# Second attention of a two-layer transformer: values weighed in two groups at the end of the same head, other batches' work moved ahead of either group

## The chip, the core and the metric

The kernel runs on one core of one Trainium2 chip. The metric is the device time of one execution in microseconds (us). The engines of the core run side by side, each through its own queue in program order: TensorE (PE: matmuls, and PEld: its weight loads), VectorE (DVE), ScalarE (ACT), GpSimd (POOL) and SyncE (SP), which issues most DMAs.

## The reference: what is computed

The input x has the shape (4, 1024, 256) in float32. The reference is two layers, each an attention and a feed-forward part with a residual and a layer norm after either. The change lies in the attention of the second layer:

```
k = x @ Wk;  v = x @ Wv                          # one key and value head of 32 columns
q = jnp.einsum('btc,qcd->bqtd', x, Wq)           # 8 query heads of 32 columns
wei = jnp.einsum('bqtd,bsd->bqts', q, k) * scale # causal mask, then softmax over s
out = jnp.einsum('bqts,bsd->btqd', softmax(wei), v).reshape(b, t, -1)
x = layernorm(x + out @ Wp + bp)
```

So there are 4 batches of 8 heads, 32 heads in all, and in each a causal 1024 by 1024 matrix of weights. All of the second attention is in the function `heads_phase`. A mixture of experts runs before it and a gated feed-forward part after it; the change touches neither.

## The kernel before

`heads_phase` walks over the 32 heads in the order n = 8 b + h (batch b, head h). The 1024 positions are 8 tiles of 128. Everything that an engine does in a head is written out by hand, one program for each engine, and counted semaphores tie the programs together.

For a head n, TensorE does the following. `scores_T(n, m)` makes the transposed scores of head n, the 36 blocks of 128 by 128 that the causal mask leaves, as nine chunks m = 0 to 8 of 512 columns (line 1660, with the mask added at line 1664). Each chunk goes to one of two PSUM banks ST, and ScalarE takes it away with an exponential (line 1768) into the SBUF tile prob. So chunk m can be started when the exponential of chunk m - 2 is done. `row(n + 1, i)` makes row tile i of the scores of the next head (line 1635, mask at line 1637), only so that VectorE can take the largest score of each row (line 1938). These go to the PSUM buffers S, of which there are two, each of two banks. `transpose_max(n + 1)` turns the eight columns of maxima into rows (line 1645), VectorE splits them into a high and a low part (lines 1947 and 1949), and SP sends them by DMA into the matrix of queries, where `scores_T` of the next head finds them. `weigh(n, first, last)` multiplies the exponentials by the values for key tiles first to last (lines 1680 and 1684, two halves of the array at a time, 64 columns each) and adds up in a PSUM bank O. ScalarE copies O out (line 1777, `copy_out`), and DMAs carry it on.

The S buffers serve all other work too. A list `SLOT` gives each use of S its number, in the order in which TensorE issues them; the use with number s takes buffer s % 2 and waits until VectorE has released use s - 2. The other work (the extras below) is: `turned(b, k)`, eight transposes of the input of batch b (line 1589); `queries(b, g)` and `keys(b)`, twelve matmuls of 512 columns each (lines 1563 to 1565); `values(b)`, eight transposes (line 1619); and `project_out(b, p)`, eight matmuls of 256 columns for a quarter of the output of a batch (line 1695). What comes out of `turned`, `queries` and `keys` is rounded on ScalarE first (`turned_high` line 1781, `queries_high` line 1785, `keys_high` lines 1790 and 1791), and VectorE then takes the remainder (`turned_low` line 1913, `queries_low` line 1918, `keys_low` line 1926), which releases S. VectorE alone ends `values` (line 1931) and `project_out` (`output`, line 1977).

Before the change, the order on TensorE in one head is: chunk 0, row 7, chunk 1, `weigh(n - 1, 4, 7)` (what is left of the head before), chunk 2, row 6, a first extra, chunk 3, row 5, chunk 4, row 4, a second extra, chunk 5, rows 3 and 2, chunk 6, rows 1 and 0, chunk 7, `transpose_max(n + 1)`, `weigh(n, 0, 1)`, chunk 8, `weigh(n, 2, 3)`. The extras stand in head 0 (`queries` of the same batch, second half), heads 1 and 2 (four `project_out` of the batch before), head 5 (two `turned`), head 6 (`queries`, `keys`) and head 7 (`values`), the last three for the next batch. The other heads have none; such a head is called plain below.

VectorE follows TensorE: eight row maxima, the two parts of the transposed maxima, then work of other batches: `residual` in heads 0 to 3 (lines 1896 to 1898), `statistics_x2` in head 3 (lines 1859 to 1863), `output_stats` (line 1983), `statistics_x3` in head 6, `invert` (line 1958), `normalise` (line 1967), and last `compare` (line 1990), a check of weights that belongs to a later part. ScalarE does the nine exponentials and between them `copy_out`, `check` (line 1810) and, in head 4, eight `normalise_x2` (line 1796), which make the input that `turned` reads. SP serves, for each head: a load for `check`, four DMAs that carry the copied O away (`unstage`), three that lay out the queries of head n + 2 (`stack`) and two for the maxima (`max_in`).

```
def weigh(n, first, last):
    ...
    upto = at[last + 1] if last + 1 < NT else len(blocks)
    pe.wait_ge(ex, PRIMED + NB * n + -(-upto // PER))
```

The last line says which exponentials a group of values waits for: `weigh(n, 0, 1)` for the first four of the nine, and any group that goes up to key tile 7 for all nine.

## Time and profile before

| | |
|---|---|
| three runs | 2201.72, 2203.27 and 2209.92 us, median 2203.27 us |
| the profiled execution | 2209.06 us, of it 2207.4 us from the first to the last instruction (the span) |
| TensorE matmul, weight load | 1867.1 us (85% of the span), 1506.1 us (68%) |
| VectorE, ScalarE, GpSimd | 1188.3 us (54%), 665.9 us (30%), 373.0 us (17%) |
| mean granted clock of TensorE | 0.916 of full speed |

Busy times count an engine's own work, not its waits. The granted clock has two levels, 1.00 (2.4 GHz) and 0.50 (1.2 GHz); a value between them is a mean over a stretch. Lines (L1660) are those of the kernel before. A head is counted here from the start of its first exponential to the start of the next head's first exponential; the first of the 32 begins at 916.46 us and the last at 1426.72 us of the span. The tiles of this part begin with m (mST is ST, mS is S, mO is O).

### The profile page before, as it was taken

Reading aid. Unit: us, or ns where it says so; the run is one execution under the profiler, and the core shown is the slowest. Engines: PE = TensorE matmul, PEld = TensorE weight load, DVE = VectorE, ACT = ScalarE, POOL = GpSimd, SP = SyncE. Lnnn points to the kernel's source line nnn. Section 1 sums busy time; section 2 is a strip of 40 time slices with the busy share of each in tenths; the row PEclk is TensorE's granted clock in tenths of the full one; section 3 lists DMA queues with packets and bytes.
Section 4 is the critical chain, followed back from the end, with each engine's and each line's share of the span. In section 5 each row is a group of like instructions: output and inputs, shape, how many; then the busy total and the mean of one; then the engine's idle time right before and its main releaser. Section 6 shows DMA issues by size and latency. Waiting matters only on the chain. (4 is left out here: it accounts for less than half of the span.)

```text
span 2207.4 us, 32001 instructions
## 1 busy us (share of the span) xinstructions
PE 1867.1 (85%) x10886; PEld 1506.1 (68%) x10887; DVE 1188.3 (54%) x2753; ACT 665.9 (30%) x1166; POOL 373.0 (17%) x312
## 2 busy tenths in 40 slices
PE   5888727888998993798989989927999999999996
PEld 4778617888988993555555555526778878878885
DVE  2566625666666756474666755623445445455353
ACT  2323212222222231253444443515222132122121
POOL 0032242222221103313040010001011011011010
PEclk9989858999999996799989999968999999999998
DMA  4112133221222212333243223225100000000000
GB/s 153 58 57 91 46 112 121 79 74 44 75 78 74 76 43 89 92 83 100 61 117 84 67 46 82 71 78 171 45 10 10 10 20 10 10 19 10 10 10 11
DMA packets 80398, 137.82 MB, mean 62 GB/s; under 512 B 10928, under 2 KB 60464, under 8 KB 78640
## 3 DMA queue, kind: packets, MB, share of 16 engines
q1 hardware_dynamic: 60768, 87.95, 13.8%
q0 software_dynamic: 9472, 38.97, 5.3%
q10 hardware_dynamic: 10064, 9.70, 1.2%
q8 instruction: 52, 0.85, 0.2%
q14 instruction: 42, 0.34, 0.1%
HBM read 84.68 MB, written 34.73 MB: 54 GB/s over the span
## 5 line engine op out<-in xcount | busy, mean ns | idle before, releaser
L1248 ACT ACTIVATE eh<-epsH,ebias 128x256 f32<-128x256 f32 x288 | 137.0, 476 | 407.5 <-PE epsH L1212 353.8
L192 PE MATMUL fmm<-fha,fh 128*128 128x512 f32 x1024 | 245.5, 400 | 11.7 <-ACT fh L287 6.2
L1938 DVE TENSOR_REDUCE mnmax<-mS 128x1 f32<-128x1024 f32 (+7 forms) x256 | 186.8, 755 | 114.9 <-PE mS L1637 111.4
L1768 ACT ACTIVATE mprob<-mST 128x512 f32<-128x512 f32 x288 | 171.7, 597 | 246.6 <-PE mST L1664 189.3
L192 PE MATMUL fmm<-fhb,fh 128*128 128x512 f32 x1024 | 242.1, 396 | 1.7 <-ACT fh L287 1.7
L192 PEld LDWEIGHTS fmm<-fha,fh 128*128 128x128 f32 x1024 | 193.1, 190 | 64.0 <-ACT fh L287 6.6
L192 PEld LDWEIGHTS fmm<-fhb,fh 128*128 128x128 f32 x1024 | 191.6, 188 | 48.2 <-ACT fh L287 2.2
L327 ACT ACTIVATE fg<-fmm,fscl 128x512 f32<-128x512 f32 x128 | 88.4, 690 | 385.8 <-PE fmm L192 385.8
L277 POOL TENSOR_TENSOR fha<-fg,fha 128x512 fp32r<-128x512 f32 x64 | 82.6, 1291 | 591.7 <-ACT fha L297 591.7
L1660 PE MATMUL mST<-mq_rows,mk_rows 128*128 128x256 f32 (+3 forms) x480 | 161.6, 392 | 7.0 <-DMA mq_rows<-mnmT_lo 3.4
L1273 DVE TENSOR_TENSOR eh_lo<-eh,eh_hi 128x256 fp32r<-128x256 f32 x288 | 157.3, 546 | 9.9
L1635 PE MATMUL mS<-mk_rows,mq_rows 96*128 96x512 f32 (+3 forms) x384 | 135.1, 409 | 32.0 <-DVE mq_lo L1918 9.3
L1684 PE MATMUL mO<-mprob,mv 128*64 128x256 f32 (+3 forms) x448 | 159.1, 486 | 0.0
L1680 PE MATMUL mO<-mprob,mv 128*64 128x384 f32 (+3 forms) x512 | 158.4, 445 | 0.0
L1660 PEld LDWEIGHTS mST<-mq_rows,mk_rows 128*128 128x128 f32 x480 | 92.1, 205 | 64.4 <-issue 44.8
L1271 DVE CAST eh_hi<-eh 128x256 fp32r<-128x256 f32 x288 | 108.8, 378 | 46.9 <-ACT eh L1248 46.2
L192 PE MATMUL fmm<-fxT,fw 128*128 128x512 f32 x512 | 123.6, 402 | 4.9 <-ACT fw L287 4.9
L1224 PE MATMUL epsY<-first_expert,eh_hi 128*128 128x256 f32 x576 | 114.1, 295 | 12.1 <-DVE eh_lo L1273 11.8
L1212 PE MATMUL epsH<-exT_hi,first_expert 128*128 128x256 f32 x576 | 110.7, 291 | 12.9 <-issue 10.8
L192 PEld LDWEIGHTS fmm<-fxT,fw 128*128 128x128 f32 x512 | 97.6, 192 | 28.6 <-ACT fw L287 5.3
L398 DVE CAST fha<-fg 128x512 fp32r<-128x512 f32 x64 | 27.4, 427 | 163.9 <-ACT fg L327 163.9
L398 DVE CAST fhb<-fg 128x512 fp32r<-128x512 f32 x64 | 27.3, 427 | 150.0 <-ACT fg L327 150.0
(280 smaller groups left out, 4039.9 us busy)
## 6 DMA issues: line engine op xcount, KB each, us to landing
first_expert<-expert_weights_dram POOLq DMA_DIRECT2D x8, 2048.0 KB, 8.1
mchecked<-ffn_weights_dram SPq DMA_DIRECT2D x32, 352.0 KB, 3.1
fstaged<-ffn_weights_dram SPq DMA_DIRECT2D x20, 512.0 KB, 3.8
ex<-slots_dram SPq DMA_DIRECT2D x37, 256.0 KB, 2.7
results_dram<-ey ACTq DMA_DIRECT2D x37, 256.0 KB, 2.1
mq_rows<-mq_hi SPq DMA_DIRECT2D x64, 128.0 KB, 2.3
axs<-xT_dram SPq DMA_DIRECT2D x4, 1024.0 KB, 6.6
axin<-x_dram SPq DMA_DIRECT2D x4, 1024.0 KB, 6.0
```

Source lines behind the costliest of these rows:

```text
L192: last = nc.tensor.matmul(ps, w, rhs[q][:, k, :], start=(k == 0 and q == 0), stop=(k == K - 1 and q == parts - 1))
L1212: last = nc.tensor.matmul(psH[m % 4][:], w1(w[b], k, m), v[:, k, :], start=(k == 0 and n == 0), stop=(k == KD - 1 and n == 2))
L1224: last = nc.tensor.matmul(psY[n][:], v[:, k, n * P:(n + 1) * P], w2(w[b], k), start=(k == 0 and q == 0), stop=(k == KF - 1 and q == 2))
L1248: nc.scalar.activation(h[:, m % 4], psH[m % 4][:], ACT.Relu, bias=bias[:, b, m:m + 1]).then_inc(h_act, 1)
L1271: nc.vector.tensor_copy(h_hi[:, m], h[:, m % 4]).then_inc(h_hi_done, 1)
L1273: nc.vector.tensor_tensor(h_lo[:, m], h[:, m % 4], h_hi[:, m], ALU.subtract).then_inc(h_done, 1)
L1635: nc.tensor.matmul(s[:, c:c1], q_rows[n % QB][:3 * HD, tile(PLACE[i])], k_rows[b % 2][:3 * HD, c:c1], start=True, stop=True)
L1660: last = nc.tensor.matmul(s[:, c:c + len(places) * P], k_rows[b % 2][:, tile(t)], q_rows[n % QB][:, places[0] * P:(places[-1] + 1) * P], s ...
L1680: nc.tensor.matmul(O[n % 2][:2 * HD, a:], v1[b % 2][:, t, :], prob[n % 2][:, c:c + width], start=(t == 0), stop=True, skip_group_check=(t ...
L1684: nc.tensor.matmul(O[n % 2][2 * HD:, :width], v1[b % 2][:, t, :], prob[n % 2][:, c:c + width], start=(t == 0), stop=True, skip_group_check ...
L1768: nc.scalar.activation(prob[n % 2][:, m * BANK:(m + 1) * BANK], ST[(NB * n + m) % 2][:], ACT.Exp).then_inc(ex, 1)
L1938: nc.vector.tensor_reduce(nmax[n % 2][:, PLACE[i]:PLACE[i] + 1], s[:, :(i + 1) * P], X, ALU.max, negate=True).then_inc(s_free, 1)
```

## The change

Values are weighed in two groups, `weigh(n, 0, 1)` and `weigh(n, 2, 7)`, both at the end of head n; nothing of a head is left for the next one. The chunks and the rows alternate one by one. The extras are moved out of that part: `first_extra` stands after `transpose_max(n + 1)`, ahead of the first group, and `second_extra` after chunk 8, ahead of the second group. The extras are also spread anew over the heads, the second half of `queries` to the batch before, `project_out` to heads 2 and 3, one `turned` to head 4. The programs of ScalarE and VectorE follow the same two functions, and some of their other work moves to other places. The diff, cut to what the text speaks of (the new SLOT order is built from the same two functions):

```diff
+    def first_extra(b, h):
+
+        if b == 0 and h == 0:
+            return ("queries", 0, 1)
+        if b and h in (2, 3):
+            return ("out", b - 1, 2 * h - 4)
+        if b + 1 < batches:
+            return {4: ("turned", b + 1, 0), 5: ("turned", b + 1, 1), 6: ("keys", b + 1), 7: ("values", b + 1)}.get(h)
+
+    def second_extra(b, h):
+
+        if b and h in (2, 3):
+            return ("out", b - 1, 2 * h - 3)
+        if b + 1 < batches:
+            return {5: ("queries", b + 1, 0), 6: ("queries", b + 1, 1)}.get(h)
...
             for n in range(TOTAL):
                 b, h = divmod(n, HEADS)
                 scores_T(n, 0)
                 row(n + 1, 7)
                 scores_T(n, 1)
-                if n:
-                    weigh(n - 1, 4, 7)
+                row(n + 1, 6)
                 scores_T(n, 2)
-                row(n + 1, 6)
-                if h == 0:
-                    queries(b, 1)
...
+                row(n + 1, 5)
                 scores_T(n, 3)
-                row(n + 1, 5)
+                row(n + 1, 4)
                 scores_T(n, 4)
-                row(n + 1, 4)
...
+                row(n + 1, 3)
                 scores_T(n, 5)
-                row(n + 1, 3)
                 row(n + 1, 2)
+                row(n + 1, 1)
                 scores_T(n, 6)
-                row(n + 1, 1)
                 row(n + 1, 0)
                 scores_T(n, 7)
                 transpose_max(n + 1)
+                extra(first_extra(b, h))
                 weigh(n, 0, 1)
                 scores_T(n, 8)
-                weigh(n, 2, 3)
-            weigh(TOTAL - 1, 4, 7)
+                extra(second_extra(b, h))
+                weigh(n, 2, 7)
...
                 for m in range(NB):
                     exponential(n, m)
-                    if more and h == 4 and m < NT:
+                    if more and h == 4 and m < 7:
                         normalise_x2(b + 1, m)
+                        if m == 6:
+                            normalise_x2(b + 1, 7)
...
-                    if m == 3 and n:
+                    if m == 1 and n:
                         copy_out(n - 1)
...
-                    if m == 6:
+                    if m == 5:
                         check(n)
+                    if m == 7:
+                        extra(first_extra(b, h))
+                    if m == 8:
+                        extra(second_extra(b, h))
...
-                row_max(n + 1, 7)
-                if b and h == 1:
-                    for piece in range(len(OUT_PAIRS)):
-                        normalise(b - 1, 1, piece)
...
-                for i in (3, 2, 1, 0):
+                for i in reversed(range(NT)):
                     row_max(n + 1, i)
                 max_rows(n + 1)
                 if b and h == 0:
                     invert(b - 1, 1)
-                if h == 4:
-                    invert(b, 0)
-                if h == 5:
+                if b and h == 1:
                     for piece in range(len(OUT_PAIRS)):
-                        normalise(b, 0, piece)
+                        normalise(b - 1, 1, piece)
                 if more and h < 4:
                     residual(b + 1, 2 * h)
                     residual(b + 1, 2 * h + 1)
-                if more and h == 3:
-                    statistics_x2(b + 1)
+                if h == 4:
+                    invert(b, 0)
+                if b and h == 4:
+                    output_stats(b - 1, 0, NT // 2)
...
+                if h == 7:
+                    for piece in range(len(OUT_PAIRS)):
+                        normalise(b, 0, piece)
+                extra(first_extra(b, h))
+                extra(second_extra(b, h))
+                if more and h == 3:
+                    statistics_x2(b + 1)
                 compare(n)
```

On VectorE, `output_stats` moves from heads 3 and 4 to heads 4 and 5.

## Rows read from the trace of the kernel before

**Rows 1.** Windows: us, busy us (instructions) of each engine, granted clock, DMA share, GB/s
```profile
916.46:1426.72 510.26, 467.62 (x2569) 277.49 (x2568) 320.84 (x673) 231.44 (x400) 69.05 (x91) 0.94 0.31 78
959.62:972.29 12.67, 12.33 (x75) 6.96 (x75) 10.03 (x27) 6.33 (x11) 0.00 (x0) 1.00 0.30 70
1004.16:1030.44 26.28, 22.15 (x99) 13.68 (x99) 9.61 (x14) 9.17 (x15) 9.66 (x13) 0.81 0.37 109
1247.48:1266.00 18.52, 16.43 (x75) 9.28 (x75) 12.90 (x35) 10.10 (x20) 2.51 (x5) 0.72 0.30 79
```

**Rows 2.** Timeline of TensorE, batch 0 head 6: a stall behind an extra
```profile
1012.41 0.56 PE L1635 MATMUL mS<-mk_rows,mq_rows 96*128 96x512 f32 x2 [1.32 <-DVE mq_lo L1918]
```

**Rows 3.** Timeline of TensorE, one plain head: start, us, line, what, count, idle before
```profile
959.01 0.50 PE L1660 MATMUL mST<-mq_rows,mk_rows 128*128 128x512 f32 x1
...
960.39 0.43 PE L1680 MATMUL mO<-mprob,mv 128*64 128x256 f32 x1
...
961.62 0.50 PE L1660 MATMUL mST<-mq_rows,mk_rows 128*128 128x512 f32 x1
...
967.43 0.27 PE L1645 MATMUL mS<-mident,mnmax 128*8 128x128 f32 x1 [0.18 <-DVE mnmax L1938]
967.63 0.64 PE L1680 MATMUL mO<-mprob,mv 128*64 128x512 f32 x1
...
969.50 0.33 PE L1660 MATMUL mST<-mq_rows,mk_rows 128*128 128x128 f32 x1
...
970.25 0.54 PE L1680 MATMUL mO<-mprob,mv 128*64 128x384 f32 x1
...
971.69 0.49 PE L1660 MATMUL mST<-mq_rows,mk_rows 128*128 128x512 f32 x1
```

**Rows 4.** Timeline of VectorE in the same head and the next
```profile
960.21 1.22 DVE L1938 TENSOR_REDUCE mnmax<-mS 128x1 f32<-128x1024 f32 x1 [1.03 <-PE mS L1637]
...
971.10 0.64 DVE L1859 BATCH_NORM_AGGREGATE mmv<-mstA 128x2 f32<-128x6 f32 x8
...
975.42 5.76 DVE L1938 TENSOR_REDUCE mnmax<-mS 128x1 f32<-128x1024 f32 x8
```

**Rows 5.** Timeline of ScalarE in the same two heads
```profile
970.36 0.60 ACT L1768 ACTIVATE mprob<-mST 128x512 f32<-128x512 f32 x1 [2.30 <-PE mST L1664]
...
974.61 0.60 ACT L1796 ACTIVATE mx<-mx,mminusA,mrstdA 128x256 f32<-128x256 f32 x1 [1.72 <-DVE mminusA L1863]
975.12 0.58 ACT L1768 ACTIVATE mprob<-mST 128x512 f32<-128x512 f32 x1
...
982.57 0.61 ACT L1796 ACTIVATE mx<-mx,mminusA,mrstdA 128x256 f32<-128x256 f32 x1
```

**Rows 6.** Timeline of TensorE: a chunk that waited for an exponential
```profile
975.74 0.45 PE L1660 MATMUL mST<-mq_rows,mk_rows 128*128 128x384 f32 x1 [0.46 <-ACT mprob L1768]
```

**Rows 7.** Timeline of TensorE: an extra of each kind and what follows it
```profile
989.36 1.05 PE L1589 MATMUL mS<-mident,mx 128*128 128x128 f32 x8
990.16 0.42 PE L1660 MATMUL mST<-mq_rows,mk_rows 128*128 128x384 f32 x1
...
1006.96 0.47 PE L1563 MATMUL mS<-mx2T_hi,mwq_hi 128*128 128x512 f32 x1
...
1009.81 0.33 PE L1660 MATMUL mST<-mq_rows,mk_rows 128*128 128x384 f32 x1
...
1069.31 1.99 PE L1695 MATMUL mS<-mwp,matt 128*128 128x256 f32 x8 [0.40 <-DVE mnmax L1938]
1070.96 0.41 PE L1660 MATMUL mST<-mq_rows,mk_rows 128*128 128x128 f32 x1
```

**Rows 8.** Windows: a stretch at either level of the clock
```profile
1013.62:1017.03 3.41, 3.41 (x10) 2.65 (x9) 0.33 (x1) 0.00 (x0) 1.44 (x3) 0.50 0.46 99
1344.00:1359.54 15.54, 13.84 (x73) 8.76 (x73) 8.72 (x17) 5.13 (x10) 0.00 (x0) 1.00 0.24 59
```

**Rows 9.** Timeline of TensorE: an idle time inside the second of these stretches
```profile
1345.90 1.32 PE L1695 MATMUL mS<-mwp,matt 128*128 128x256 f32 x5 [1.12 <-DVE matt L1967]
```

More of the change, by code:

```diff
@@ L1319, in rows_of @@
         return [("row", n, i) for i in reversed(range(NT))]
-    def slots_of(b, h):
-        rows = rows_of(HEADS * b + h + 1) if HEADS * b + h + 1 < TOTAL else [None] * NT
-        first, second = [], []
-        if h == 0:
-            first = [("queries", b, 1)]
-        if b and h in (1, 2):
-            first, second = [("out", b - 1, 2 * h - 2)], [("out", b - 1, 2 * h - 1)]
-        if b + 1 < batches:
-            if h == 5:
-                first, second = [("turned", b + 1, 0)], [("turned", b + 1, 1)]
-            if h == 6:
-                first, second = [("queries", b + 1, 0)], [("keys", b + 1)]
-            if h == 7:
-                first = [("values", b + 1)]
-        most = [("max", HEADS * b + h + 1)] if rows[0] else []
-        return [s for s in (*rows[:2], *first, *rows[2:4], *second, *rows[4:], *most) if s]
+    def first_extra(b, h):
[10 more added lines that the diff above has]
+            return {5: ("queries", b + 1, 0), 6: ("queries", b + 1, 1)}.get(h)
+    def slots_of(b, h):
+        n = HEADS * b + h + 1
+        rows, most = (rows_of(n), ("max", n)) if n < TOTAL else ([None] * NT, None)
+        return [s for s in (*rows, most, first_extra(b, h), second_extra(b, h)) if s]
     order = [("turned", 0, 0), ("turned", 0, 1), ("queries", 0, 0), ("keys", 0), ("values", 0), *rows_of(0), ("max", 0)]
@@ L1709, in _, with extra @@
             transpose_max(0)
+            def extra(key):
+                if key and key[0] == "out":
+                    project_out(*key[1:])
+                if key and key[0] == "turned":
+                    turned(*key[1:])
+                if key and key[0] == "queries":
+                    queries(*key[1:])
+                if key and key[0] == "keys":
+                    keys(*key[1:])
+                if key and key[0] == "values":
+                    values(*key[1:])
             for n in range(TOTAL):
@@ L1810, in check, with extra @@
                 nc.scalar.activation(check_round[:, n % 2], checked[:, n % 2], ACT.Copy).then_inc(check_hi, 1)
+            def extra(key):
+                if key and key[0] == "turned":
+                    turned_high(*key[1:])
+                if key and key[0] == "queries":
+                    queries_high(*key[1:])
+                if key and key[0] == "keys":
+                    keys_high(*key[1:])
             for t in range(NT):
@@ L2029, in _, with extra @@
             max_rows(0)
+            def extra(key):
+                if key and key[0] == "out":
+                    output(*key[1:])
+                if key and key[0] == "turned":
+                    turned_low(*key[1:])
+                if key and key[0] == "queries":
+                    queries_low(*key[1:])
+                if key and key[0] == "keys":
+                    keys_low(*key[1:])
+                if key and key[0] == "values":
+                    values_in(*key[1:])
             for n in range(TOTAL):
@@ L2060, in _ @@
                     invert(b - 1, 1)
-                if h == 4:
-                    invert(b, 0)
-                if h == 5:
+                if b and h == 1:
                     for piece in range(len(OUT_PAIRS)):
-                        normalise(b, 0, piece)
+                        normalise(b - 1, 1, piece)
                 if more and h < 4:
@@ L2068, in _ @@
                     residual(b + 1, 2 * h + 1)
-                if more and h == 3:
-                    statistics_x2(b + 1)
+                if h == 4:
+                    invert(b, 0)
+                if b and h == 4:
+                    output_stats(b - 1, 0, NT // 2)
                 if b + 2 < batches and h == 4:
                     plan(b + 2)
-                if b and h == 3:
-                    output_stats(b - 1, 0, NT // 2)
-                if b and h == 4:
+                if b and h == 5:
                     output_stats(b - 1, NT // 2, NT)
```

46 lines of the change are left out of this document (removed).

## The prediction

> **What bounds the kernel now.** I read the windows first, then the timelines of TensorE, VectorE and ScalarE in one plain head, then the stalls. The 31 heads from the first exponential of the first head to that of the last take 510.26 us; a plain head takes 12.67 us, of which TensorE is busy 12.33 us at full clock [rows 1]. So a plain head is bound by TensorE. The heads with extras are not: the head with `queries` and `keys` takes 26.28 us, at a mean clock of 0.81 [rows 1], and in it TensorE stood idle for 1.32 us, once of several times, because the S buffer that its next row needed still held an extra that ScalarE and VectorE had to take out [rows 2]. Over the stretch TensorE is idle 510.26 - 467.62 = 42.6 us, where 31 plain heads would make it 31 x 0.34 = 10.5 us, and the clock is 0.94 [rows 1]. That surplus, 32 us, and the half-clock time behind such stalls are what there is to win.
>
> **Removed: the group between the chunks.** In the plain head [rows 3] chunk 0 starts at 959.01 and `transpose_max` at 967.43, 8.42 us that I call the row part. The old third group lies in it, from 960.39 to the next chunk at 961.62, 1.23 us. Without it TensorE would be through after 7.19 us. VectorE must be asked as well: its first row maximum starts 960.21 - 959.01 = 1.20 us after chunk 0, and the eight of them, where nothing held them up, took 5.76 us (975.42 to 981.18) [rows 4]; `transpose_max` waits for the last of them, 0.18 us of idle [rows 3]. That is 1.20 + 5.76 + 0.18 = 7.14 us. The two agree, and I take 7.2 us for the row part. The chunks' exponentials, 0.60 us each [rows 5], lie beside it, since the chunks now come about 0.8 us apart.
>
> **Added: one longer group.** The groups of one head are 10, 12 and 16 blocks of 128 columns deep (key tiles 4 to 7, 2 and 3, 0 and 1; two instructions a matmul, the deeper half of the array counts). They took 1.23 us, 971.69 - 970.25 = 1.44 us and 969.50 - 967.63 = 1.87 us [rows 3], which is 0.107 us a block and 0.16 us a group. A group of 22 blocks is then 0.16 + 22 x 0.107 = 2.51 us. The Trainium skill (TensorEngine Tiling (Array Packing), Key Properties) says that a change of tiling mode drains TensorE; by that rule the 0.16 us belongs to the switch and is saved once a head, as I count it, and were it a cost of the single matmuls the time would be 31 x 0.16 = 5 us higher. The slope through the three rows goes with the rule.
>
> **Added: a wait.** `weigh(n, 2, 7)` waits for all nine exponentials, and the ninth belongs to chunk 8, the work right ahead of it. From the start of chunk 8 (969.50) to the end of that exponential (970.36 + 0.60) are 1.46 us [rows 3, 5], and TensorE goes on 0.04 us after an exponential ends (975.74 against 975.12 + 0.58) [rows 5, 6]: 1.50 us in place of the 0.75 us from chunk 8 to its follower [rows 3]. So a head without a second extra gets a hole of 0.75 us. Bounds: 0.71 us (no wake-up) and 0.89 us (a wake-up as long as the 0.18 us above). Behind the hole in TensorE's queue stand the next head's chunk 0 and row 7, for which ScalarE and VectorE wait. In heads with a second extra that work fills the hole.
>
> **Moved: the extras.** On TensorE, from start to follower: `turned` 0.80 us, `queries` or `keys` 2.85 us, a quarter of `project_out` 1.65 us [rows 7]; `values` is eight transposes too, 0.80 us. All these ran before as well. What goes is their stalls. From `queries` to the row that waited for its buffer are 1012.41 - 1009.81 = 2.60 us [rows 2, 7], the full price of taking an extra out. After the first extra now come 1.87 + 0.75 us before S is wanted again, after the second 2.51 us and then the next chunk 0; row 6, which needs that buffer, comes another 1.3 us later. So the stall is covered; the cover gone, it costs up to 2.6 us an extra. In the queues of the others: ScalarE's rounding (one instruction an extra, two for `keys`) stands behind exponentials 7 and 8, off the path; VectorE's remainders stand behind `residual`, which ends 3.7 us after `transpose_max` (967.43 to 971.10) [rows 3, 4], about when the first of them is ready. `copy_out` moves up with the group that it waits for, so SP's four DMAs for it leave earlier, and its two DMAs for the maxima get 6.1 us instead of 4.26 us (967.43 to 971.69) [rows 3] before chunk 0 needs them. `check`, `normalise`, `invert` and GpSimd's copies of the reciprocals keep a head or more of slack. All of these I cost at nothing.
>
> **Head 4.** Here the cover is missing. VectorE's `statistics_x2` and `compare` at the end of head 3 run from 971.10 to 975.42, so row 7 of head 4 was taken 3.73 us after its chunk 0 instead of 1.20 us [rows 3, 4]. After the change there are 13.28 - 7.2 = 6.08 us from `transpose_max` to the next chunk 0, not 4.26 us, so in batch 0 it is taken at 1.9 us; in batches 1 and 2, the second `project_out` of head 3 ends 0.2 + 1.65 + 1.87 + 0.75 + 1.65 = 6.1 us after `transpose_max`, VectorE takes it out by 7.0 us (about 0.7 us, an estimate from 1.22 us for a maximum over 1024 columns [rows 4], and 0.2 us until it is seen), the 4.32 us follow, and the next chunk 0 comes at 12.53 + 3.30 - 7.2 = 8.6 us: 2.7 us. `turned` now needs all eight `normalise_x2` in the same head, and these took from 974.61 to 982.57 + 0.61, 8.57 us [rows 5]. They start 0.81 us before VectorE comes to row 7 (974.61 against 975.42), at 1.1 us and 1.9 us, so `turned` starts at 9.7 us and 10.4 us, not at 7.4 us. That gives 9.7 + 0.80 + 1.87 + 1.50 + 2.51 = 16.4 us and 17.1 us. TensorE is idle twice for 1 to 2 us, and the clock falls here already (0.72 in such a head of batch 2 [rows 1]). A stretch of 3.41 us at half clock [rows 8] does half its work, 1.7 us; I add one in batch 0 and 1.5 in the others: 18.1, 19.6 and 19.6 us. Bounds: 16.4 and about 22 us.
>
> **Sum.** A head with a filled hole is 7.2 + 0.2 (`transpose_max`, 967.43 to 967.63) + 1.87 + 0.75 + 2.51 = 12.53 us, with an open one 13.28 us.
>
> - 12 plain heads: 12 x 13.28 = 159.4
> - 6 with two `project_out`: 6 x (12.53 + 3.30) = 95.0
> - 3 with `turned` and `queries`: 3 x 16.2 = 48.6
> - 3 with `keys` and `queries`: 3 x 18.23 = 54.7
> - 3 with `values`: 3 x 14.1 = 42.3
> - 3 of head 4: 57.3
> - the first head, 13.28 + 2.85 and 0.6, an estimate for a start at half clock of which VectorE's pace hides the most: 16.7
>
> Together 474.0 us in place of 510.26, 36.3 us less. The last head, without rows, gets the hole and no gain: 0.6 us. Net 35.7 us. The profiled execution (2209.06 us) would go to 2173.4 us. The median of the runs shown, 2203.27 us, lies 5.8 us under it; from the median I get 2167.6 us, say 2168 us.
>
> **Rivals.** (1) *The extras still stall.* Rows 7 and 6 of the next head wait for VectorE after all: its remainder ends about 0.1 us after the next chunk 0, and `compare` then ends just as row 7 is ready, a margin of some 0.1 us. For: head 4 shows such a delay. Against: row 6 has 1.3 us. One us in each of the 12 heads with two extras and all bounds of head 4 the bad way (8 us): 20 us of the gain go, 2188 us.
>
> (2) *No change: the row part stays.* VectorE is busy 10.03 us of a plain head [rows 1]; were it what paces the row part, taking 1.23 us from TensorE would only make it wait longer. Then 31 x 1.22 = 38 us come back: 2206 us. Against: the 5.76 us without a break [rows 4].
>
> (3) *Slower: the hole costs the clock.* Place: the hole before `weigh(n, 2, 7)`, in 19 open heads with a successor. After 1.32 us of idle the clock fell, and in 3.41 us TensorE then got ten matmuls started [rows 2, 8]. If each open head paid two stretches, 2 x 1.7 us, the price is 65 us: 2233 us. It decides from 36 / 1.7 = 21 stretches on, about one an open head. Against: between 1344.00 and 1359.54 TensorE was idle 1.12 us in one piece, longer than the hole, and the clock stayed at 1.00 [rows 8, 9]. The Trainium skill (Perfetto Trace Analysis, Matmul Optimizations) says that the matmul engine scales its power with utilization, so that matmuls should run back to back; by that rule a hole in every plain head is just what to avoid. The trace agrees behind the idle time of 1.32 us and not behind that of 1.12 us.
>
> **How the numbers follow.** Forecast 0.61 (2156 to 2180 us, its ends set by head 4 and the hole), rival 1 0.20, rival 2 0.10, rival 3 0.09. A measurement of this kernel tells about 0.5% from no change, 11 us. The forecast and rival 1 lie below 2192 us: faster 0.81; rival 2: same 0.10; rival 3: slower 0.09. The range takes in the forecast and rival 1 with a margin for the spread of the runs: 2155 to 2197 us; left out are rival 3, most of rival 2 and a little below.
>
> **What would show it.** In the changed trace: plain heads of 13.3 us with `transpose_max` 7.2 us after chunk 0 (8.4 is rival 2); an idle time of about 0.7 us before the first matmul of the second group, named as a wait for the exponential, in plain heads and not in heads 2, 3, 5, 6; a head with `keys` and `queries` of about 18.2 us without a stall over 0.5 us; head 4 at 18 to 20 us with two idle times; the clock of the stretch at 0.97 or more (lower in plain heads is rival 3). I am wrong in the main if the 31 heads do not come to 465 to 485 us.

## The result, and the profile after

The changed kernel takes 2177.99 us (median of 4 runs, 2171.70 to 2181.43) against 2202.49 us for the kernel before on the same chip: a ratio of 0.9881, 95% interval 0.9846 to 0.9916. Run again with the experiments it took 2182.13 us (6 runs, 2169.47 to 2189.78), ratio 0.9892 (0.9867 to 0.9918). So it is about 1.1% faster, some 24 us; 2168 us had been forecast.

The profiled execution after took 2181.43 us, the one before 2209.06 us, a difference of 27.6 us. All of it lies between the first exponential of the attention and the last group of its last head. The rows answer to [rows 1]: the 31 heads, a plain head, the head with `keys` and `queries`, head 4 of batch 0, and the last head up to its last group.

Windows of the changed kernel (us, busy us and instructions of PE, PEld, DVE, ACT and POOL, granted clock, DMA share, GB/s):

```profile
916.55:1397.45 480.90, 449.11 (x2583) 280.05 (x2582) 315.36 (x674) 229.69 (x400) 66.88 (x91) 0.97 0.32 83
1311.75:1325.08 13.33, 12.21 (x75) 7.31 (x75) 8.32 (x16) 6.21 (x11) 0.00 (x0) 1.00 0.30 74
1010.11:1028.36 18.25, 17.81 (x99) 11.59 (x99) 9.44 (x15) 9.17 (x14) 4.85 (x7) 1.00 0.22 55
974.16:993.74 19.58, 17.40 (x83) 10.34 (x83) 10.08 (x23) 10.93 (x20) 6.55 (x9) 0.74 0.37 94
1397.45:1412.48 15.03, 11.83 (x51) 5.98 (x50) 0.90 (x2) 9.67 (x19) 0.00 (x0) 0.77 0.04 9
```

Two things go opposite ways. The plain head has become slower, 13.33 us for 12.67 us [rows 1]. The head with `keys` and `queries` has become much faster, 18.25 us at full clock for 26.28 us at 0.81. Who waits for whom has changed with it. Waits of TensorE over the attention in the changed kernel (what waits, for whom: us in total, times, longest):

```profile
PE mO L1684 <- ACT mprob L1767: 13.7, 20, 0.7
PE mS L1639 <- DVE mnmax L1939: 10.9, 30, 1.6
PE mS L1649 <- DVE mnmax L1939: 5.0, 27, 0.2
...
PE mS L1593 <- ACT mx L1795: 2.6, 3, 1.4
```

Before, the same view had the row matmuls waiting for VectorE's remainders of the extras, for `queries`, `keys` and `turned` in this order (a stall of this kind is [rows 2]):

```profile
PE mS L1635 <- DVE mq_lo L1918: 9.3, 7, 1.3
PE mS L1635 <- DVE mk_rows L1926: 7.8, 3, 2.6
PE mS L1635 <- DVE mx2T_lo L1913: 7.1, 6, 1.6
```

These 24.2 us are gone, and the mean clock of the 31 heads has risen from 0.94 to 0.97. New is the first line: 20 times the second group waits 0.69 us for the last exponential, 13.7 us together. The timeline of TensorE in a plain head shows the place (compare [rows 3]):

```profile
1311.14 0.50 PE L1664 MATMUL mST<-mq_rows,mk_rows 128*128 128x512 f32 x1
...
1318.37 0.27 PE L1649 MATMUL mS<-mident,mnmax 128*8 128x128 f32 x1 [0.18 <-DVE mnmax L1939]
1318.57 0.64 PE L1684 MATMUL mO<-mprob,mv 128*64 128x512 f32 x1
...
1320.44 0.33 PE L1664 MATMUL mST<-mq_rows,mk_rows 128*128 128x128 f32 x1
...
1321.95 0.54 PE L1684 MATMUL mO<-mprob,mv 128*64 128x384 f32 x1 [0.69 <-ACT mprob L1767]
...
1324.47 0.50 PE L1664 MATMUL mST<-mq_rows,mk_rows 128*128 128x512 f32 x1
```

From chunk 0 to `transpose_max` are 7.23 us (8.42 us before), the first group takes 1.87 us, chunk 8 with the hole 1.51 us, the second group 2.52 us.

### The profile page after: what moved, and what is told of

It reads as the page before. It is cut to its first block and busy times, and to the rows that moved or that the text cites. A ratio compares the mean times of both kernels' runs of the same rounds, so it can differ in the third digit from the quotient of the medians.

```text
span 2179.7 us, 32000 instructions
## 1 busy us (share of the span) xinstructions
PE 1849.2 (85%) x10886; PEld 1507.9 (69%) x10887; DVE 1182.8 (54%) x2753; ACT 664.0 (30%) x1166; POOL 370.8 (17%) x312
## 5 line engine op out<-in xcount | busy, mean ns | idle before, releaser
L1939 DVE TENSOR_REDUCE mnmax<-mS 128x1 f32<-128x1024 f32 (+7 forms) x256 | 180.6, 753 | 95.2 <-PE mS L1641 92.2
L1684 PE MATMUL mO<-mprob,mv 128*64 128x384 f32 (+3 forms) x512 | 143.1, 423 | 13.7 <-ACT mprob L1767 13.7
L1688 PE MATMUL mO<-mprob,mv 128*64 128x256 f32 (+3 forms) x448 | 143.5, 461 | 0.0
```

Of the source, the lines that this page charges most:

```text
L1684: nc.tensor.matmul(O[n % 2][:2 * HD, a:], v1[b % 2][:, t, :], prob[n % 2][:, c:c + width], start=(t == 0), stop=True, skip_group_check=(t ...
L1688: nc.tensor.matmul(O[n % 2][2 * HD:, :width], v1[b % 2][:, t, :], prob[n % 2][:, c:c + width], start=(t == 0), stop=True, skip_group_check ...
L1939: nc.vector.tensor_reduce(nmax[n % 2][:, PLACE[i]:PLACE[i] + 1], s[:, :(i + 1) * P], X, ALU.max, negate=True).then_inc(s_free, 1)
```

## Experiments

Each kernel is compared with the kernel before, run on the same chip; the experiments ran on three chips, on which the kernel before took 2204.06 to 2205.92 us. "31 heads" is the time from the first head's first exponential to the last head's, as in [rows 1], read from the profile. In the kernels with the old extras (before, groups only) head 4 holds no `turned`. The time of the 31 heads includes the first head, which took from 15.5 us ("extras only") to 21.0 us ("half maxima") at a clock between 0.90 and 0.68; a difference of a few us between two profiles can be that alone.

| kernel | median us | ratio, 95% interval | 31 heads | plain head | three heads 4 |
|---|---|---|---|---|---|
| before | 2202.49 | 1 | 510.26 | 12.67 | 14.24, 17.64, 18.51 |
| changed | 2177.99 | 0.9881 (0.9846 to 0.9916) | 480.90 | 13.33 | 19.59, 19.83, 20.13 |
| changed, again | 2182.13 | 0.9892 (0.9867 to 0.9918) | 475.06 | 13.33 | 16.52, 18.77, 18.58 |
| extras only | 2161.32 | 0.9800 (0.9780 to 0.9820) | 465.07 | 12.68 | 17.83, 16.05, 17.71 |
| groups only | 2237.68 | 1.0147 (1.0127 to 1.0168) | 538.17 | 13.22 | 13.91, 17.42, 17.44 |
| second group split | 2165.57 | 0.9826 (0.9805 to 0.9847) | 468.90 | 12.58 | 19.63, 18.02, 19.44 |
| chunk 8 early | 2158.56 | 0.9789 (0.9770 to 0.9808) | 459.31 | 12.03 | 19.15, 18.61, 18.66 |
| `turned` later | 2172.18 | 0.9859 (0.9831 to 0.9887) | 467.49 | 13.33 | 14.15, 17.39, 14.77 |
| split, statistics, `turned` | 2150.90 | 0.9760 (0.9742 to 0.9778) | 454.23 | 12.58 | 14.89, 13.46, 13.45 |
| extras only, statistics, `turned` | 2154.97 | 0.9772 (0.9755 to 0.9789) | 454.74 | 12.68 | 14.78, 13.56, 13.56 |
| chunk 8 early, statistics, `turned` | 2152.49 | 0.9763 (0.9743 to 0.9784) | 448.52 | 12.04 | 18.00, 14.44, 16.07 |
| the same, groups adjoining | 2152.28 | 0.9760 (0.9742 to 0.9778) | 452.61 | 12.04 | 19.28, 14.44, 14.44 |
| late exponential | 2189.02 | 0.9932 (0.9910 to 0.9954) | 489.50 | 13.82 | 16.71, 20.46, 20.40 |
| half maxima | 2152.11 | 0.9753 (0.9727 to 0.9779) | 455.34 | 12.38 | 17.88, 18.49, 18.43 |

### Which half of the change brought the gain

The first kernel has the extras in their new places and heads, and the groups, the rows and `copy_out` as before: three groups, the third under the next head's chunks, rows after the chunks as they were. VectorE's other work stays where the change put it. The diff is against the changed kernel.

```diff
                 scores_T(n, 1)
-                row(n + 1, 6)
+                if n:
+                    weigh(n - 1, 4, 7)
                 scores_T(n, 2)
+                row(n + 1, 6)
...
                 extra(second_extra(b, h))
-                weigh(n, 2, 7)
+                weigh(n, 2, 3)
```

> Only the extras (and with them the places of the copies) stand where the change put them; the values are weighed in three groups in the old places, the last of them under the next head's chunk 0, and the row matmuls follow the chunks as before. Theory: the gain comes from the extras' stalls alone, and the two groups in the same head cost some 0.65 us in each head without a second extra, since they open a hole of 0.69 us ahead of the second group. Then the plain heads go back from 13.33 to 12.7 us, the 31 heads from first score to first score take about 470 us in place of 480.9, and the kernel runs at some 2166 us, 10 to 13 us under the changed kernel. Rival: with the old third group at the head of the next head, the extras stall as before, since a matmul that waits for the exponentials then stands behind them; the groups are needed for the gain, the heads with keys stay above 20 us and the kernel takes 2180 us or more.

Windows: the 31 heads, a plain head, the head with `keys` and `queries`:

```profile
917.18:1382.25 465.07, 446.23 (x2569) 263.41 (x2568) 317.14 (x669) 234.83 (x400) 65.87 (x91) 0.99 0.33 86
958.11:970.79 12.68, 12.34 (x75) 6.96 (x75) 10.04 (x27) 6.44 (x11) 0.00 (x0) 1.00 0.30 70
1005.11:1023.44 18.33, 17.99 (x99) 11.25 (x99) 9.51 (x15) 9.40 (x15) 6.50 (x9) 1.00 0.34 95
```

The heads with extras are as short as in the changed kernel, and the plain heads are back at 12.68 us. It is faster than the changed kernel by 17 to 21 us. The rival falls: the old third group does not make the extras stall. What this kernel takes over is itself a bundle (new places, new heads, VectorE's work in a new order), and its parts were not run one by one. But the head with `keys` and `queries` holds the same two extras before and after, 99 matmuls each time, so there it is not their spreading over the heads that took the stalls away.

The second kernel is the kernel before with the groups alone changed; the diff is against the kernel before.

```diff
                 scores_T(n, 1)
-                if n:
-                    weigh(n - 1, 4, 7)
                 scores_T(n, 2)
...
                 scores_T(n, 8)
-                weigh(n, 2, 3)
+                weigh(n, 2, 7)
```

> Only the groups are changed: key tiles 0 and 1, then 2 to 7, in the same head; the extras (turned, queries, keys, values) and the order of chunks and row matmuls stay as before. Theory: the extras' places carried the gain, so their stalls stay (heads with keys 24 to 26 us) and the groups alone add some 0.6 us to each plain head (12.67 to 13.3): 2200 to 2222 us, no faster than before. Rival: the third group was what made the extras late, and taking it out of the next head carries the gain: at most 2190 us.

Windows of the 31 heads and the head with `keys` and `queries`, then the longest waits of TensorE over the attention:

```profile
918.31:1456.48 538.17, 472.21 (x2583) 292.93 (x2582) 318.86 (x674) 228.30 (x399) 66.82 (x91) 0.93 0.29 75
1013.01:1040.51 27.50, 22.45 (x99) 14.03 (x99) 9.52 (x14) 9.06 (x14) 3.79 (x6) 0.81 0.17 42
```

```profile
PE mO L1680 <- ACT mprob L1765: 21.3, 31, 0.7
PE mS L1635 <- DVE mq_lo L1915: 9.3, 7, 1.3
PE mS L1635 <- DVE mx2T_lo L1910: 8.2, 6, 1.6
PE mS L1635 <- DVE mk_rows L1923: 7.7, 3, 2.6
```

It is 1.5% slower than before. The stalls behind the extras are all there, and the hole comes on top in 31 heads, 21.3 us together. The loss was larger than the upper end expected, 2222 us. A plain head pays 0.55 us (13.22 for 12.67), which over 31 heads is 17 of the 27.9 us by which they grew; the rest, 10.9 us, lies in heads with extras, such as the first heads of later batches (20.1 us for 17.9 us, at a clock of 0.83 for 0.90). The two halves do not add: +27.9 us and -45.2 us for the 31 heads would be -17.3 us, and the whole change gave -29.4 and -35.2 us. Two losses of the groups alone are missing in the whole change: the hole in 12 heads, which the extras fill there, and the 10.9 us in heads with extras, whose stalls are gone there. That these two make up the whole difference is not shown.

### The hole, and what a separate stretch of narrow matmuls costs

In the changed kernel the second group is issued as two adjoining ones, so that its first half waits for seven exponentials only.

```diff
-                weigh(n, 2, 7)
+                weigh(n, 2, 3)
+                weigh(n, 4, 7)
```

> The changed kernel with the second group issued as two adjoining ones, key tiles 2 and 3 and then 4 to 7, so that the first of them waits for seven exponentials of the head and not for all. Theory: the idle 0.69 us ahead of the second group is the wait for the last exponential and lies on TensorE's path; it falls below 0.1 us in the 19 heads and more that have it, plain heads go from 13.33 to 12.6 to 12.8 us, and the kernel to about 2165 us (-11 to -15). Rival: the wait only moves, to the third group or to the next head's first transposes of the row, and the time stays within 4 us of the changed kernel's.

Window of a plain head:

```profile
957.15:969.73 12.58, 12.14 (x75) 7.32 (x75) 10.78 (x32) 6.21 (x11) 0.00 (x0) 1.00 0.31 72
```

A plain head falls from 13.33 to 12.58 us: the hole is worth 0.75 us a head, all on TensorE's path, and one group more in the same stretch costs nothing. The kernel falls by 12 to 17 us.

The next kernel closes the hole in another way, with two groups.

```diff
-                weigh(n, 0, 1)
                 scores_T(n, 8)
+                weigh(n, 0, 1)
```

> The changed kernel with chunk 8 of the scores moved ahead of the first group, so that its exponential runs beside the first group (two groups as in the changed kernel). Theory: the hole is only that exponential's latency; it goes, plain heads take 12.5 to 12.6 us, as in the kernel with the second group split (12.58 us), and the kernel 12 to 14 us less than the changed one. Rival: the first group stands where the hole was and the 0.69 us turn up elsewhere (the first group then waits, or chunk 8 waits for the exponential before last): plain heads stay above 13 us.

Timeline of TensorE from `transpose_max` to the next head's chunk 0:

```profile
1300.39 0.27 PE L1649 MATMUL mS<-mident,mnmax 128*8 128x128 f32 x1 [0.18 <-DVE mnmax L1939]
1300.41 0.33 PE L1664 MATMUL mST<-mq_rows,mk_rows 128*128 128x128 f32 x1
...
1301.17 0.64 PE L1684 MATMUL mO<-mprob,mv 128*64 128x512 f32 x1
...
1305.19 0.50 PE L1664 MATMUL mST<-mq_rows,mk_rows 128*128 128x512 f32 x1
```

The plain head takes 12.03 us, 0.5 us less than expected, and the kernel is 19 to 24 us under the changed one, where 12 to 14 us were expected, and 7 us under the one with the split group. Chunk 8 follows `transpose_max` after 0.02 us, where a group followed it after 0.20 us; both groups together take 4.02 us, where in the changed kernel, with chunk 8 between them, they took 1.87 + 2.52 = 4.39 us. 0.18 + 0.37 = 0.55 us: this is what it costs TensorE here to enter and leave the narrow groups (128 by 64) once more. It is not a cost of the number of groups, since the split kernel has one more in the same stretch. The Trainium skill (TensorEngine Tiling (Array Packing), Key Properties) says that changing the tiling mode drains TensorE. The rows agree in that a change costs time, 0.55 us here; what TensorE does in it they do not show.

In the changed kernel the hole was also made longer: the ninth exponential of each head is done twice.

```diff
+                if m == 8:
+                    act.wait_ge(late, PRIMED + n)
+                    nc.scalar.activation(spare[:], ST[(NB * n + m) % 2][:], ACT.Exp).then_inc(late, 1)
                 nc.scalar.activation(prob[n % 2][:, m * BANK:(m + 1) * BANK], ST[(NB * n + m) % 2][:], ACT.Exp).then_inc(ex, 1)
```

> The changed kernel with the ninth exponential of each head done twice, first into a spare buffer that nobody reads: the hole ahead of the second group grows by one exponential (0.60 us). Theory: the hole lies on TensorE's path and costs its length only: 1.2 to 1.3 us of idle in the 19 open heads, plain heads 13.9 us, clock 1.00 in them, the kernel 10 to 14 us over the changed one. Rival (the hole costs the clock, from a longer hole on): plain heads with stretches at half clock, 15 us or more, the kernel over 2210 us.

Window of a plain head, and the second group in it:

```profile
949.39:963.22 13.83, 12.21 (x75) 7.32 (x75) 9.59 (x18) 6.70 (x13) 0.00 (x0) 1.00 0.27 66
```

```profile
960.09 0.54 PE L1685 MATMUL mO<-mprob,mv 128*64 128x384 f32 x1 [1.18 <-ACT mprob L1771]
```

The hole is 1.18 us, the plain head 0.5 us longer, the clock still 1.00. The kernel is 7 to 11 us slower than the changed one; 19 open heads x 0.5 us are 9.5 us; 10 to 14 us were expected, since the hole grew by 0.49 us and not by the 0.60 us of an exponential. A hole of this length in a plain head costs its length and no clock.

### Who paces the row part

In the changed kernel the row maxima are taken over about half of each row; the other half is left out of the maximum.

```diff
-                nc.vector.tensor_reduce(nmax[n % 2][:, PLACE[i]:PLACE[i] + 1], s[:, :(i + 1) * P], X, ALU.max,
+                nc.vector.tensor_reduce(nmax[n % 2][:, PLACE[i]:PLACE[i] + 1], s[:, :(i + 2) // 2 * P], X, ALU.max,
```

> The changed kernel with the row maxima taken over about the first half of each row's columns (the rest of the columns is left out of the maximum), which cuts VectorE's eight maxima from 5.8 to about 3.6 us. It asks who paces the 7.2 us from chunk 0 to the transposes of the maxima. If TensorE does, but for its two waits of 0.25 and 0.18 us on the maxima: 6.9 to 7.0 us, plain heads 13.05 us, the kernel 6 to 9 us less. If VectorE's chain does: 6.2 us or less, plain heads 12.3 us or less, 30 us less.

Timeline of VectorE in a plain head, first of the changed kernel, then of this one:

```profile
1312.34 5.43 DVE L1939 TENSOR_REDUCE mnmax<-mS 128x1 f32<-128x1024 f32 x7 [5.19 <-PE mS L1641]
1317.94 0.29 DVE L1939 TENSOR_REDUCE mnmax<-mS 128x1 f32<-128x128 f32 x1 [0.16 <-PE mS L1641]
```

```profile
1291.38 2.04 DVE L1939 TENSOR_REDUCE mnmax<-mS 128x1 f32<-128x512 f32 x3 [5.20 <-PE mS L1641]
1293.70 1.03 DVE L1939 TENSOR_REDUCE mnmax<-mS 128x1 f32<-128x384 f32 x2 [0.27 <-PE mS L1641]
1295.10 0.62 DVE L1939 TENSOR_REDUCE mnmax<-mS 128x1 f32<-128x256 f32 x2 [0.37 <-PE mS L1641]
1296.02 0.29 DVE L1939 TENSOR_REDUCE mnmax<-mS 128x1 f32<-128x128 f32 x1 [0.30 <-PE mS L1641]
```

In the changed kernel seven maxima run with hardly a break for 5.43 us, and the eighth follows: the next row's scores lie ready before VectorE is through with the last. With shorter maxima VectorE waits between them, so TensorE now sets the pace; the plain head falls from 13.33 to 12.38 us, by 0.95 us, so TensorE's own row part is 7.23 - 0.95 = 6.28 us (6.27 us from chunk 0 to `transpose_max` in this kernel's timeline). The kernel is 26 to 30 us faster, close to what was expected if VectorE paces. TensorE's busy time in the changed kernel, 12.21 us of 13.33, hides this: over most of the row part it shows matmuls as busy that wait for VectorE.

The kernel before already had this. VectorE in its plain head, right behind the first maximum of [rows 4]:

```profile
962.65 4.64 DVE L1938 TENSOR_REDUCE mnmax<-mS 128x1 f32<-128x896 f32 x7 [1.21 <-PE mS L1637]
```

There too the last seven maxima run without a break. The old third group, 1.23 us on TensorE, shows as the 1.21 us that VectorE waits ahead of them.

### Head 4

In the changed kernel the first half of `turned` is moved ahead of the second group of head 4, where it stood ahead of the first.

```diff
-            return {4: ("turned", b + 1, 0), 5: ("turned", b + 1, 1), 6: ("keys", b + 1), 7: ("values", b + 1)}.get(h)
+            return {5: ("turned", b + 1, 1), 6: ("keys", b + 1), 7: ("values", b + 1)}.get(h)
...
-            return {5: ("queries", b + 1, 0), 6: ("queries", b + 1, 1)}.get(h)
+            return {4: ("turned", b + 1, 0), 5: ("queries", b + 1, 0), 6: ("queries", b + 1, 1)}.get(h)
```

> The changed kernel with the first transposes of the next batch's rows (turned, first half), in head 4, moved from ahead of the first group to ahead of the second one. Theory: head 4's 19.6 to 20.1 us come from TensorE standing at the head of these transposes until ScalarE has normalised the rows and VectorE has copied them, twice, and from the half clock after it; 2.5 us further on less is left to wait for: head 4 takes 14 to 16 us, and the kernel 12 to 16 us less (about 2164). Rival: ScalarE's normalisation stands ahead of the head's own exponentials, so the groups wait as long as the transposes did; head 4 gains under 2 us each and the kernel under 6.

Windows of head 4 in batch 0 and in batch 1:

```profile
971.39:985.54 14.15, 13.03 (x83) 8.10 (x83) 9.93 (x22) 10.80 (x20) 3.41 (x6) 1.00 0.39 99
1093.50:1110.90 17.40, 15.84 (x83) 9.54 (x83) 11.81 (x29) 11.05 (x21) 4.32 (x7) 0.80 0.36 89
```

Two heads 4 are at 14.2 and 14.8 us, the third at 17.4 us with a clock of 0.80. The medians fall by 6 and 10 us against the two of the changed kernel, less than expected, and the runs overlap (2164.83 to 2177.32 here). By the times alone it is not settled.

How much head 4 varies is seen in the changed kernel itself. In its second profile the head of batch 0 ran at full clock, below what was expected:

> The changed kernel once more, beside the others of this call. Both theories: a ratio to the kernel before of 0.985 to 0.992, plain heads of 13.3 us with a hole of 0.69 us, and head 4 between 18 and 20 us. It gives the base for the three that follow.

Windows of head 4 in batches 0 and 1 of the changed kernel's second profile:

```profile
970.41:986.93 16.52, 13.27 (x83) 8.16 (x83) 10.08 (x23) 10.79 (x21) 5.19 (x8) 1.00 0.39 99
1094.92:1113.69 18.77, 14.92 (x83) 9.02 (x83) 11.94 (x30) 10.90 (x20) 6.43 (x9) 0.91 0.36 98
```

The same instructions of batch 0 took 19.58 us at a clock of 0.74 in the first profile. The three heads 4 differ by 59.55 - 53.87 = 5.68 us between the two profiles, and the 31 heads by 5.84 us. In the first profile TensorE's stalls in head 4 of batch 0 are these, in its timeline:

```profile
976.72 0.62 PE L1639 MATMUL mS<-mk_rows,mq_rows 96*128 96x512 f32 x2 [0.94 <-DVE mnmax L1939]
...
983.43 1.94 PE L1593 MATMUL mS<-mident,mx 128*128 128x128 f32 x8 [0.56 <-ACT mx L1795]
...
990.61 0.54 PE L1684 MATMUL mO<-mprob,mv 128*64 128x384 f32 x1 [0.69 <-ACT mprob L1767]
```

The second profile has the same three, of 0.93, 1.44 and 0.69 us, and one of 0.18 us. So after the same first idle time, 0.94 and 0.93 us, the clock fell in the one and stayed in the other. Over the ten runs of the changed kernel the shorter times come with the higher mean clock: 2169.47 and 2171.30 us at 0.926 and 0.925, 2189.78 us at 0.916.

### Put together

Four kernels combine these edits; all four also take `statistics_x2` ahead of the extras in VectorE's queue of head 3, and keep `turned` ahead of head 4's last group. (ScalarE's `normalise_x2` gets a wait for the outputs of two batches before, since they read the buffer that it writes.)

```diff
+                if more and h == 3:
+                    statistics_x2(b + 1)
                 extra(first_extra(b, h))
                 extra(second_extra(b, h))
-                if more and h == 3:
-                    statistics_x2(b + 1)
```

With the split group:

> Three edits together on the changed kernel: the second group split in two as in e3; the first half of turned, in head 4, ahead of the second group as in e5; and the statistics of the next batch's rows taken ahead of the extras in VectorE's queue at the end of head 3. Theory: the prices add, since they lie in different heads: plain 12.58 us, head 4 13.5 to 14.2 us in all three batches, the 31 heads about 453 us in place of 480.9, the kernel 2145 to 2155 us, ratio to before 0.974 to 0.979. Rival: with the hole gone, head 4 falls back to waiting for ScalarE's eight normalisations and the two edits share one gain: 31 heads above 462 us, no better than 2160 us.

Window of head 4 in batch 1:

```profile
1092.97:1106.43 13.46, 13.09 (x83) 8.17 (x83) 10.05 (x21) 10.69 (x20) 3.42 (x6) 1.00 0.41 104
```

The prices add: 454.23 us for the 31 heads, 2150.90 us. Head 4 of batches 1 and 2 takes 13.5 us, 0.9 us over a plain one. So the place of `turned` and VectorE's order at the end of head 3 together made head 4 slow; the order alone was not tried. The traces tell the two apart. With `turned` later alone, TensorE's wait for `normalise_x2` is gone from head 4, and the wait of row 5 for the maxima stays; with VectorE's order as well, that one shrinks. The row matmuls of head 4 in batch 1, first with `turned` later alone, then in this kernel:

```profile
1096.68 0.62 PE L1639 MATMUL mS<-mk_rows,mq_rows 96*128 96x512 f32 x2 [1.56 <-DVE mnmax L1939]
```

```profile
1094.84 0.62 PE L1639 MATMUL mS<-mk_rows,mq_rows 96*128 96x512 f32 x2 [0.25 <-DVE mnmax L1942]
```

In batch 0, whose head 3 has no extras that the statistics could be taken ahead of, it is still 1.70 us, and that head 4 takes 14.89 us.

With three groups in the old places, the extras moved:

> The kernel with only the extras moved (three groups in their old places) plus the two edits for head 4: the first half of turned ahead of the last group of the head, and the statistics ahead of the extras in VectorE's queue. Theory: plain heads 12.68 us as in e1, head 4 about 14 us in place of 16.1 to 17.8, the 31 heads 452 to 455 us, the kernel 2146 to 2156 us, within 4 us of e7: three groups in the same head and three groups in two heads then cost the same, 0.1 us a head. Rival: the third group at the head of the next head holds TensorE against row 7 and so the extras of head 4 stall again: 31 heads above 460 us.

It came out as expected, 2154.97 us, 4 us over the split kernel. In the kernel with the extras only, two further heads lost 0.9 us each, as chunk 0 of the next head waited for the maxima's DMA. Timeline of TensorE in that kernel:

```profile
1050.09 0.50 PE L1664 MATMUL mST<-mq_rows,mk_rows 128*128 128x512 f32 x1 [0.91 <-DMA mq_rows<-mnmT_lo]
```

The changed kernel has one wait for that DMA, 3.1 us ahead of the very first chunk, and none in later heads; its way from `transpose_max` to chunk 0 is longer.

With chunk 8 early:

> Chunk 8 ahead of the first group (as in e6), the first half of turned ahead of the second group of head 4, and the statistics ahead of the extras in VectorE's queue. Theory: the prices add: plain heads 12.03 us as in e6, head 4 13.4 to 14.9 us as in e7, 31 heads 443 to 447 us, the kernel 2138 to 2147 us, 5 to 12 us under e7. Rival: what e6 won over the split group was not TensorE's own work but slack that another wait takes: no better than e7, 2150 us.

The 31 heads are 5.7 us shorter than with the split group, but the kernel, 2152.49 us, is no faster, and misses what was expected. Of the 5.7 us the first head makes 3.9 us (15.95 us at a clock of 0.89, 19.88 us at 0.68). The 0.54 us in each plain head were won (12.04 us), but the three heads 4 gave back 48.5 - 41.8 = 6.7 us. In batches 1 and 2 chunk 8, now earlier, waited 0.76 us for an exponential that stands behind the normalisations; in batch 0 the wait for the maxima grew to 2.23 us; and the clock fell in batches 0 and 2. Outside the attention, where the edit touches nothing, this profile lost 7.7 us against the other: the attention began 4.9 us later, at 919.70 us, and from its last group to the end it took 2.75 us more.

With the second extra ahead of both groups too, except in head 4:

```diff
                 scores_T(n, 8)
+                if h != 4:
+                    extra(second_extra(b, h))
                 weigh(n, 0, 1)
-                extra(second_extra(b, h))
+                if h == 4:
+                    extra(second_extra(b, h))
                 weigh(n, 2, 7)
```

> The same as e8, and outside head 4 the second extra also stands ahead of the first group, so that in every head but head 4 the two groups follow each other without other matmuls between them. Theory: each separate stretch of narrow matmuls costs 0.5 to 0.6 us to enter and leave (plain heads went from 12.58 to 12.03 us when two stretches became one), so the 12 other heads with a second extra fall by that too, those with two output projections from 16.13 to 15.6 us, and the kernel by some 6 us against e8: 2132 to 2141 us. Rival: the second extra now comes too early for its buffer, since VectorE must first take the transposed maxima, or the extras' buffers come late for the next head's rows: no gain or a loss in these heads.

Window of a head with two `project_out`, and the waits of TensorE that are new:

```profile
1083.12:1098.74 15.62, 15.18 (x91) 10.50 (x91) 13.60 (x41) 6.21 (x11) 0.00 (x0) 1.00 0.25 59
```

```profile
PE mS L1567 <- DVE mx2T_lo L1919: 5.9, 3, 2.0
```

The heads with `project_out` fell by 0.51 us and those with `keys` by 0.48 us (18.18 to 17.70 us), so the price of a stretch holds there too. In head 5 `queries` now stands right behind `turned` and waits 2.0 us for its remainder on VectorE, three times; the first group had covered that. The rival was right in these three heads, and the kernel gains nothing. The split kernel, the three groups with moved extras and these two lie within about 4 us and can't be told apart; all beat the changed kernel by 1.1 to 1.3%. The obvious next step, adjoining groups except in heads 4 and 5, was not tried.

## Why the prediction was right, and where it was not

The sign, and the mechanism that it rested on, were right. The forecast of 2168 us was 10 us too low; 2178 us lies in the range and below the 2188 us of the first rival. The second measurement, 2182.13 us, lies in the range too, but above the 2180 us at which the forecast's own part of it ended. Step by step:

- **The extras' stalls.** Right, and shown: 24.2 us of waits for remainders are gone, the head with `keys` and `queries` takes 18.25 us (18.23 worked out). With the extras alone moved, the whole gain and more is there.
- **The hole.** Right: 0.75 us worked out; 13.33 - 12.58 = 0.75 us between the changed kernel and the split one.
- **The row part, 7.2 us.** The number was right (7.23 us), one of its two workings was not. VectorE's chain, 7.14 us, sets it; TensorE's own row part is 6.28 us. The 8.42 - 1.23 = 7.19 us were not a second, independent working: VectorE's chain set the 8.42 us as well, and the third group lay in it as VectorE's 1.21 us of waiting, so that taking it off left the same chain. Rival 2 had the right engine and the wrong size.
- **The groups.** 2.51 us for 22 blocks measured 2.52 us. The 0.16 us went to the stretch and not to the group, as assumed; but the whole price of a stretch is 0.55 us. The fit counted from the start of a group, so it left out the 0.18 us ahead of it, and for the two groups in one stretch, 38 blocks, it gives 4.23 us where 4.02 us were measured. That the three rows lie on one slope did not tell whether the 0.16 us belonged to the switch; the split kernel, with one group more at no cost, did.
- **The extras' own price.** Mis-sized. `project_out` costs (16.18 - 12.58) / 2 = 1.80 us in the split kernel, not 1.65, and `values` 13.51 - 12.58 = 0.93 us, not 0.80. [Rows 7] had them ahead of a chunk; here a narrow group follows. In the kernel with adjoining groups, which has both in one head (head 2 of batch 1), a `project_out` takes 1.62 us to its follower ahead of a chunk and 1.88 us ahead of a group. With `turned` in head 5 that is 2.1 + 0.5 + 0.5 = 3.1 us of the sum.
- **Head 4.** 57.3 us worked out, 59.55 and 53.87 us measured. The 16.4 us without loss of clock for batch 0 measured 16.52 us. What the clock takes differs between executions: 3 us in the same head of two profiles. The prediction added one stretch of 3.41 us at half clock in batch 0; in the first profile the clock stood at 0.50 there for 10.24 us, in the second never.
- **First and last head.** The first took 17.58 us (16.7 worked out), the last 1.7 us more than before (0.6 worked out), 1.0 us in the second profile. 2.0 us together in the first profile.
- **The sum.** 474.0 us worked out, 480.90 and 475.06 us in two profiles. In the first, the 31 heads miss by 6.9 us and the last head by 1.1 us, which is 8 of the 10 us. The profiled execution before was above the median and the gain worked out from it was taken to the median of the runs; that is right for many runs, but single profiles of the changed kernel lie 12 us apart.
- **Rival 1** did not come: no row of the waits after names a remainder. **Rival 3** did not come: 0.69 and even 1.18 us in every plain head left the clock at 1.00. The Trainium skill (Perfetto Trace Analysis, Matmul Optimizations) says that power scales with utilization and matmuls should run back to back. The plain heads, with one hole each, show nothing of it; head 4, with three stalls, had a clock of 0.74 in one profile and 1.00 in the other, so it shows there at most at times.

What the prediction left unsaid is the most useful result: the sum itself had the plain heads at 13.28 us, 0.6 us over before, so the new groups were a cost by its own numbers. Priced alone, by the same terms, the extras' part would have come out better than the whole.

## What to carry over

Price the parts of a change one by one and ask which part pays; here the extras alone gained 43 us, and the new groups cost 17 to 21 us of it. Put work that needs a long answer from another engine where something else fills the time, and look for the one wait that a merged group inherits from its last piece: splitting it again cost nothing. When two workings of one stretch agree, check that neither holds waits in its busy time, and that they do not measure the same chain twice.

## Not expected of the hardware

Entering and leaving the narrow matmuls once cost 0.55 us (12.58 to 12.03 us in a plain head; 0.51 and 0.48 us in heads with `project_out` and with `keys`). In the first head the same instructions took 15.95 us in one kernel and 18.87 us in another (both with chunk 8 early), at a granted clock of 0.89 and 0.69: a stretch at 1.2 GHz that begins ahead of the attention ends in it, over 11 us after its start in the slower case and under 4 us in the other. The head that was shorter began 4.8 us later, so that the heads ended within 2 us of each other (935.65 and 933.73 us). Head 4 moved the time of the changed kernel by 5.7 us between two profiles, as much as several of the edits.
